# A four-layer graph network on one core: the two attention passes run their engines one step apart, node-id work moves into the relation pass, and ScalarE makes every other quad of one-hots

## The edit

1. **Engines one step apart** (`steps` in place of `slots`). In step q PE turns quad q+2 and fetches quad q+1 (before: q+1 and q), so DVE's score of q uses a fetch of the step before. DVE makes the one-hot of q+3 (before: r+2), then adds quad q-9 (before: r-8, at the end of the step), then weights q-8, scores q, and does the link piece last. The passes run over 202 quads instead of 204.
2. **Node-id work inside the relation pass.** DVE, PE and ACT do the same operations spread over the first 88 quads of that pass, between one-hots; PE uses the eighth PSUM bank (`spare_bank`), and the one-hots of that pass lie in another ring of 7 quads (`rel_oh`) instead of 12. The addition of `be` to all scores (L1458) moves there too. POOL clears `acc` for pass 2 only after `links_set`.
3. **ScalarE makes the one-hots of odd quads in pass 3** (`odd_hot`): four ACTIVATEs `|iota - dst|`, and one `relu(1 - that)`.

The diff, cut to its core:

```diff
+REL_BUFS = 7
+SET_AT = 4
+END_AT = SET_AT + 4 * SETS + 4
+LATER = REL_BUFS + 1
...
-        def slots(body):
+        def steps(body):
 
             for i in range(BODIES + 2):
-                body(i // CHUNKS, i % CHUNKS, i < BODIES, 0 < i <= BODIES, i > 1)
+                for k in range(4):
+                    body(i, k, 4 * i + k, 0 < i <= BODIES)
 
         def field_out(copy, engine, i):
 
...
                         bass.IndirectOffsetOnAxis(ap=idx_b[:, t:t + 1], axis=0)).then_inc(quad_in[q % QUADS], 16)
 
             for n, table, ring in ((2, gat_table, gat_ring), (3, kv_table, kv_ring)):
-                if n == 3:
+                if n == 2:
+                    pool.wait_ge(links_set, 1)
+                else:
                     pool.wait_ge(acc_used, 1)
                 nc.gpsimd.memset(acc[:, :, :], 0.0).then_inc(added, 2 * HALF)
                 for i in range(2):
...
+                def turn_out(q):
+                    act.wait_ge(tr_done, at_turn[ph] + q + 1)
+                    nc.scalar.activation(oht_ring[:, q % 2, :, :], psT[:, q % 2, :, :], ACT.Copy).then_inc(oht_rdy, 1)
+                def odd_hot(q):
+                    if q >= QUADS:
+                        act.wait_ge(agg, at_agg[ph] + QUAD * (q + 1 - QUADS))
+                    for j in range(QUAD):
+                        t = q * QUAD + j
+                        ins = nc.scalar.activation(span_oh[:, q % QUADS, j, :], iota[:, :], ACT.Abs,
+                                                   bias=dst_local[:, t:t + 1], scale=-1.0)
+                    ins.then_inc(apart_rdy, 1)
+                    act.wait_ge(apart_rdy, q // 2 + 1)
+                    nc.scalar.activation(span_oh[:, q % QUADS, :, :], span_oh[:, q % QUADS, :, :], ACT.Relu,
+                                         bias=ones[:, 0:1], scale=-1.0).then_inc(odd_rdy, 1)
+                def body(i, k, q, linking):
+                    done = at_chunk[ph] + i
+                    if linking and k == 3:
+                        act.wait_ge(diff_turned, done)
+                        nc.scalar.activation(ex((i - 1) % CHUNKS),
+                                             link_bank[:, 64:64 + P].rearrange("p (t h) -> p t h", h=HEADS),
+                                             ACT.Exp, scale=-1.0).then_inc(ex_rdy, 1)
+                    if q + 2 < NQ_FULL:
+                        turn_out(q + 2)
+                    if n == 3 and k % 2 == 0 and q + 3 < NQ_FULL:
+                        odd_hot(q + 3)
+                    if linking and k == 2:
+                        act.wait_ge(diff_rdy, done)
+                        nc.scalar.activation(rescale[:, 1:2], rescale[:, 0:1], ACT.Exp, scale=-1.0)\
+                            .then_inc(rescale_exp, 1)
+                if n == 3:
+                    odd_hot(1)
+                turn_out(0)
+                turn_out(1)
+                steps(body)
...
-                def turn(q, r):
-                    pe.wait_ge(oh_rdy, q + (at_oh[ph] + 1))
+                def turn(q):
+                    if n == 2:
+                        pe.wait_ge(oh_rdy, at_oh[ph] + q + 1)
+                    elif q % 2 == 0:
+                        pe.wait_ge(oh_rdy, at_oh[ph] + q // 2 + 1)
+                    else:
+                        pe.wait_ge(odd_rdy, q // 2 + 1)
                     for j in range(QUAD):
-                        ins = nc.tensor.transpose(psT[:, r % 2, j, :], span_oh[:, r % QUADS, j, :], ident)
+                        ins = nc.tensor.transpose(psT[:, q % 2, j, :], span_oh[:, q % QUADS, j, :], ident)
                     ins.then_inc(tr_done, 1)
+                def fetch(q, blocks):
+                    pe.wait_ge(oht_rdy, at_oht[ph] + q + 1)
+                    pe.wait_ge(quad_rdy, at_quad[ph] + q - 1)
+                    for j in range(QUAD):
+                        ins = nc.tensor.matmul(psG[:, q % 2, j, 0:width], oht_ring[:, q % 2, j, :], rows(blocks[j]),
+                                               start=True, stop=True)
+                    ins.then_inc(got, 1)
 
...
+                def body(i, k, q, linking):
+                    done = at_chunk[ph] + i
+                    if linking and k == 0:
+                        pe.wait_ge(quad_rdy, at_quad[ph] + min(q, NQ_FULL))
+                        pe.wait_ge(diff_rdy, done - 1)
+                        nc.tensor.transpose(turn_bank[:, 0:P], sc_ring[:, (i - 1) % CHUNKS, :], ident).then_inc(sc_turned, 1)
+                    if q + 2 < NQ_FULL:
+                        turn(q + 2)
+                    if q + 1 < NQ_FULL:
+                        if k == 3:
+                            held["blocks"] = blocks_of(ENG.PE, 0, QUAD * (q + 1), BODY)
+                        at = QUAD * ((k + 1) % 4)
+                        fetch(q + 1, held["blocks"][at:at + QUAD])
+                    if 0 <= q - 8 < NQ_FULL:
+                        if k == 0:
+                            held["places"] = blocks_of(ENG.PE, 64, QUAD * (q - 8), BODY, QUAD - 1)
+                        sum_quad(q - 8, held["places"][QUAD * k:QUAD * k + QUAD])
...
+                turn(0)
+                turn(1)
+                fetch(0, held["blocks"][0:QUAD])
+                steps(body)
...
                 if q % QUAD == 0:
                     blocks = blocks_of(ENG.PE, 0, QUAD * q, BODY)
+                    if 0 <= q - SET_AT < 4 * SETS:
+                        turn_ids((q - SET_AT) // 4)
+                    if 0 <= q - END_AT < 20:
+                        spread_ends((q - END_AT) // 4)
...
                     ins = nc.tensor.matmul(block_sums[:, bass.ds(blocks[QUAD * (q % QUAD) + j], 1), :],
-                                           span_oh[:, q % QUADS, j, :], row_ring[:, (QUAD * q + j) % SPAN, :],
+                                           rel_oh[:, q % REL_BUFS, j, :], row_ring[:, (QUAD * q + j) % SPAN, :],
...
-                def body(g, c, a_, b_, c_):
...
-                    if c_:
...
-                        if a_:
...
-                            hot(g * QUADS + (r + 2), r + 2)
-                        if c_:
...
-                            V.tensor_tensor(rows, rows, ex.rearrange("p s (h o) -> p s h o", o=1)
-                                            .to_broadcast([P, QUAD, HEADS, HD]), ALU.mult).then_inc(wgt_rdy, 1)
-                        if a_:
...
-                            score(g, r, sc_ring[:, c, QUAD * HEADS * k:QUAD * HEADS * (k + 1)])
-                        if b_:
-                            pieces[k](ch, c - 1)
-                        if c_:
...
-                            add_quad(g * QUADS + (r - 8), bases[k])
-                    if b_ and c_:
...
+                held = {}
+                def body(i, k, q, linking):
+                    if q + 3 < NQ_FULL and (n == 2 or k % 2 == 1):
+                        if q + 3 >= QUADS:
+                            dve.wait_ge(agg, at_agg[ph] + QUAD * (q + 4 - QUADS))
+                        hot(q + 3)
+                    if 0 <= q - 9 < NQ_FULL:
+                        if k == 1:
+                            held["bases"] = blocks_of(ENG.DVE, 96, (i - 2) * (QUAD + 1), QUAD, NBX - QUAD)
...
+                        add_quad(q - 9, held["bases"][(k - 1) % 4])
+                    if k == 0 and i > 2:
+                        scale_first(i - 2, blocks_of(ENG.DVE, 96, (i - 3) * (QUAD + 1) + QUAD, 1)[0])
+                    if 0 <= q - 8 < NQ_FULL:
...
+                        V.tensor_tensor(rows, rows, ex.rearrange("p s (h o) -> p s h o", o=1)
+                                        .to_broadcast([P, QUAD, HEADS, HD]), ALU.mult).then_inc(wgt_rdy, 1)
+                    if q < NQ_FULL:
+                        dve.wait_ge(got, at_got[ph] + q + 1)
...
+                        score(q, sc_ring[:, i % CHUNKS, QUAD * HEADS * k:QUAD * HEADS * (k + 1)])
+                    if linking:
+                        pieces[k](i - 1)
...
+                at = q - LATER
+                if 0 <= at - SET_AT < 4 * SETS and q % 4 == 0:
+                    compare_ids((at - SET_AT) // 4)
+                if at == END_AT - 3:
...
+                if 0 <= at - END_AT < 20 and q % 4 == 0:
...
+                    dve.wait_ge(tile_ends, i + 1)
+                    V.tensor_copy(to, spare_bank[0:HEADS, 0:to.shape[1]]).then_inc(ends_copied, 1)
+                if at == END_AT + 20:
+                    set_links()
+                if at == END_AT + 24:
+                    V.tensor_tensor(sc_t, sc_t, rep(be[:], T), ALU.add)
+                if q >= REL_BUFS:
+                    dve.wait_ge(agg, at_agg["1"] + QUAD * (q - REL_BUFS + 1))
+                V.tensor_tensor(rel_oh[:, q % REL_BUFS, :, :], rep(iota[:, :], QUAD),
                                 bc(dst_local[:, QUAD * q:QUAD * q + QUAD], P), ALU.is_equal).then_inc(oh_rdy, 1)
```

304 lines of the change are left out of this document (123 added, 181 removed).

## The program it belongs to

```python
# layer 0: graph convolution; sums go to the edges' SOURCE nodes
agg = segment_sum(edge_weight[:, None] * (h @ W0)[dst], src)
x0  = h + relu(batchnorm(agg + bias) * gamma + beta)
# layer 1: one weight matrix per relation
out = segment_sum((h @ w_rel)[src, edge_type], dst)
# layer 2: graph attention, 8 heads of 16
alpha = leaky(x_src . a_src + x_dst . a_dst)      # per edge and head
alpha = exp(alpha - max(segment_max(alpha, dst), 0)[dst]) / segment_sum(...)
out = segment_sum(x[src] * alpha, dst)
# layer 3: transformer attention, 8 heads of 16, with an edge bias
score = sum(Q[dst] * K[src]) / 4 + (edge_attr @ We + be)
prob  = exp(score - segment_max(score, dst)[dst]) / segment_sum(...)
x = x + segment_sum(prob * V[src], dst) @ Wo + bo
```

## Where the time went without the edit

| | us |
|---|---|
| median of 3 runs (5731.12 to 5798.65) | 5755.76 |
| the profiled execution | 5805.98 |
| its span | 5804.2 |
| PE busy | 3228.5 (56%) |
| DVE busy | 2541.6 (44%) |
| ACT busy | 546.8 (9%) |
| POOL busy | 3304.0 (57%) |
| mean granted TensorE clock, share of full speed | 0.68 |

### Profiler output for the unedited kernel

The page is one execution under the profiler, slowest core; times in us unless marked ns, Lnnn a source line. Parts: engine busy times, 40 slices in busy tenths (PEclk is TensorE's granted clock), DMA queues, the critical chain, the costliest instruction groups (busy, mean ns, idle before and its releaser), DMA issues.

```text
span 5804.2 us, 57697 instructions
## 1 busy us (share of the span) xinstructions
PE 3228.5 (56%) x17853; PEld 2785.6 (48%) x17853; DVE 2541.6 (44%) x5832; ACT 546.8 (9%) x1141; POOL 3304.0 (57%) x3283
## 2 busy tenths in 40 slices
PE   6633333333785333333346777888864566666666
PEld 5533333333682222232235666666753555555555
DVE  7722222222662111111124555555553666667675
ACT  2200010100001000000001111111111111111111
POOL 2266666666104666666645666666624666666661
PEclk6576666666896555555556666666666888888887
DMA  3311111111553111111111111111102222222221
GB/s 110 125 46 46 44 43 43 43 43 44 182 194 118 46 47 45 47 46 47 46 44 39 47 47 45 47 47 46 47 23 74 84 80 82 80 81 80 80 84 37
DMA packets 162116, 377.36 MB, mean 65 GB/s; under 512 B 59963, under 2 KB 72132, under 8 KB 160892
## 3 DMA queue, kind: packets, MB, share of 16 engines
q0 software_dynamic: 118656, 276.72, 16.5%
q1 hardware_dynamic: 38706, 94.06, 4.5%
q10 hardware_dynamic: 4474, 2.92, 0.2%
HBM read 292.49 MB, written 83.61 MB: 65 GB/s over the span
## 4 chain that ended last, share of the span: by engine, by line
PE 33%; another core or an unknown queue 22%; issue 20%; DVE 19%; DVEq 2%; DMA 2%; POOL 1%; ACTq 0%; ACT 0%; POOLq 0%; SPq 0%
PE banks L823 6%; PE banks L1006 6%; PE banks L799 5%; PE banks L979 3%; PE banks L783 3%; PE banks L789 2%; DVE work L1604 2%; DVE work L1601 2%; PE banks L953 2%; DVE work L1161 2%; DVEq L1025 2%; DVE arena L1067 2%; DVE arena L1034 1%; PE banks L772 1%
## 5 line engine op out<-in xcount | busy, mean ns | idle before, releaser
L599 POOL DMA_INDIRECT work<-rel_table,idx_b x808 | 787.5, 975 | 682.3 <-DMA rel_table<-work 325.1
L613 POOL DMA_INDIRECT work<-kv_table,idx_a x808 | 825.1, 1021 | 556.0 <-PE banks L789 247.2
L613 POOL DMA_INDIRECT work<-gat_table,idx_a x808 | 822.0, 1017 | 477.8 <-issue 222.0
L583 POOL DMA_INDIRECT msgs<-work,idx_a x808 | 807.7, 1000 | 434.6 <-issue 230.6
L1006 PE MATMUL banks<-work,arena 128*128 128x128 f32 x1616 | 409.6, 371 | 750.8 <-issue 695.2
L1006 PEld LDWEIGHTS banks<-work,arena 128*128 128x128 f32 x1616 | 334.1, 270 | 826.6 <-issue 826.0
L799 PE MATMUL banks<-work,arena 128*128 128x136 f32 x3264 | 643.2, 358 | 57.5 <-DVE work L1161 45.8
L799 PEld LDWEIGHTS banks<-work,arena 128*128 128x128 f32 x3264 | 584.1, 259 | 128.7 <-issue 113.8
L943 PE MATMUL banks<-ident_w,arena 128*128 128x128 f32 x824 | 186.6, 369 | 755.8 <-DVE arena L1034 523.0
L1559 DVE TENSOR_TENSOR arena<-iota,dst_local 128x512 f32<-128x512 f32 x202 | 136.2, 695 | 986.5 <-remote 804.7
L1450 DVE TENSOR_TENSOR work<-banks,arena 128x512 f32<-128x512 f32 x204 | 140.8, 690 | 919.8 <-remote 772.5
(11 more groups left out here) (297 smaller groups left out, 4506.8 us busy)
## 6 DMA issues: line engine op xcount, KB each, us to landing
work<-msgs SPq DMA_DIRECT2D x101, 516.0 KB, 4.6
msgs<-work,idx_a POOLq DMA_INDIRECT x808
work<-rel_table,idx_b POOLq DMA_INDIRECT x808
work<-gat_table,idx_a POOLq DMA_INDIRECT x808
work<-kv_table,idx_a POOLq DMA_INDIRECT x808
rel_table<-work SPq DMA_DIRECT2D x25, 512.0 KB, 2.6
attr<-in_edge_attr SPq DMA_DIRECT2D x50, 250.0 KB
rec<-work SPq DMA_DIRECT2D x1, 6400.0 KB, 18.5
```

Source lines behind the costliest of these rows:

```text
L583: nc.gpsimd.indirect_dma_start(msgs, bass.IndirectOffsetOnAxis(ap=idx_a[:, t:t + 1], axis=0), msg_ring[:, t % SPAN, :], None, bounds_check ...
L599: nc.gpsimd.indirect_dma_start(row_ring[:, t % SPAN, :], None, rel_table, bass.IndirectOffsetOnAxis(ap=idx_b[:, t:t + 1], axis=0)).then_in ...
L613: nc.gpsimd.indirect_dma_start(ring[:, t % SPAN, :], None, table, bass.IndirectOffsetOnAxis(ap=idx_a[:, t:t + 1], axis=0)).then_inc(quad_i ...
```

## Measured

Change in run time: -3.6%.

The changed kernel takes **5561.44 us** (median of 4 runs, 5553.16 to 5568.27) where the kernel before takes 5775.32 in the same job: a ratio of 0.9638, 95% interval 0.957 to 0.9706. That is 214 us less, against a forecast of 205.

The account below looks back on a forecast made before the run. POOL was taken as close to the bound, held by waits for landings and PE's sums; -46 - 124 - 17 - 33 + 15 = -205 us from the 5756 us median gave 5551 us, 8 in 10 between 5440 and 5705.

Parts of the forecast that it names:

- Part 1 takes the loop off the path: Attention passes: score uses a fetch made a step before, so its 120.5 us wait goes and PE and DVE overlap.
- The pace behind it: Attention passes at POOL's landing-held relation pace, 5.67 plus 0.19: 5.86 and 5.85 us per quad, -46 and -124 us.
- The ends: End of each attention pass: two quads fewer at 4.25 us between the last additions, -17 us.
- Part 3 at nothing: Pass 3: one-hots moved to ScalarE relieve DVE, already under POOL's pace, so counted 0.
- the gain: Before the relation pass: with node-id work gone, the first message sum starts sooner, -33 us.
- the price: Relation pass: moved node-id work slows POOL, +15 us, between 0 and all 31.
- One sign: Attention passes: a pass still waiting over 150 us for sums would prove the steps wrong.
- the first: Rival, attention passes: POOL never held, 5.29 and 5.30 us per quad, total 5339 us; chance 0.13.
- the half gain: Rival, attention passes: link round trips still hold PE in some steps, -85 - 35, total 5636 us; chance 0.15.
- the falling clock: Rival, attention passes: PE drops to the lower clock and bounds at 6.31 us per quad, total 5725; chance 0.13.
- ScalarE's cover: Rival, pass 3: ACT's one-hots are not covered or something else fails, +160 at most, total 5711; chance 0.03.
- The fourth: Rival, attention passes: late landings, affected quads cost 7.41 us; on half of them total 5847, slower; chance 0.06.

Follow-up runs that it names:

- e1: Changed kernel with node-id work back ahead of the message sums and VectorE making every one-hot, so engines one step apart alone; 5603.72 us, ratio 0.968.
- e4: Changed kernel with only two of the four gathers of each quad issued in both attention passes; 5049 us.
- e8: Changed kernel without the relation pass's matmuls, PE only waiting and raising the count; 5477 us.
- e5: Changed kernel with POOL clearing a spare 128x512 tile after every fourth gather of both attention passes; 5518.72 us, ratio 0.9645.
- e3: Changed kernel with VectorE making every one-hot in pass 3 too, none on ScalarE; 5579.81 us, ratio 0.9622.
- e11: Changed kernel with ScalarE making the one-hots of every other quad in the first attention pass as well; 5521 us.
- e2: Changed kernel with the node-id work and the addition of be back ahead of the message sums; 5610.35 us, ratio 0.9686.
- the first group: The runs e1 to e4, made on one chip, where the kernel before took 5802.6 us.
- e10: Changed kernel with POOL clearing a spare 128x512 tile after every fourth gather of the relation pass alone; 5543 us.

## Afterwards

### Why the prediction was right, step by step

- **Part 1 takes the loop off the path: right.** The 120.5 us of the score's wait for its fetch are gone, and e1 shows that this part alone brings both passes to 5.95. e4 shows how much room it made: without POOL's full rate the loop runs at 4.6 to 4.8.
- **The pace behind it: right in size, wrong in its reason.** 5.86 was forecast, 5.93 and 5.94 came: -136 us instead of -170. The prediction took the relation pass's 5.67 as the pace where landings hold POOL. They don't: e8 waits for none, and the score, whose wait for a landing was said to grow, has no wait at all; what it waited for before was PE's fetch, also in the 117.1 us called "remote". What the relation pass showed was PE held up while gathers are issued in a row, and the attention passes ran into something that looks the same; so the row was the right one to lean on, for a reason that the prediction didn't have. That part of the hit is luck. The 0.19 us added for a dearer instruction has no standing: POOL's instruction fell from 1026 to 979 ns in pass 3, and e5 added 0.5 us of work per quad, and neither moved the pace. Why the limit is 5.9 there and 5.7 in the relation pass stays open.
- **The ends: mis-sized.** -17 forecast for two quads less in each pass, -67.5 measured. In the tails POOL no longer issues, so they run at the loop's pace, and that is what part 1 changed: in pass 2, 12 additions 3.30 us apart (4179.16 to 4215.42) against 14 at 4.45 (4255.17 to 4312.98). The step priced the quads that were dropped by the earlier trace rows and left the others at their old price.
- **Part 3 at nothing: right** (e3, and e11 in the other pass).
- **Part 2: the gain right** (-34.7 for -33, 35 in e2, 22 by e1), **the price not more than forecast** (2.6 in this pair, 14 in the first group, for 15). The gather beside the 6.95 us addition still takes 6.57 us, so VectorE does shut POOL out there, as the Trainium skill (SBUF — State Buffer, Who interferes with whom) has it; but its rule with every microsecond charged, 31, is not what the pass paid. e10 shows why: most of what POOL loses there comes out of its waits (70 us more work, 7 us more time).
- **What was to show it.** The paces, the clock and the sum after the scatter came as named. Not so: waits of 98 and 50 us for PE's sums where under 50 was said, the relation pass at 1147 us, just under its 1150, and landings before the score, which came to nothing instead of growing. One sign said that the steps would be wrong: a pass that still waits over 150 us for sums. Since the "remote" waits of POOL are for sums too, it came true, with 162 and 184 us. Before it was 174 and 262. The sign was badly chosen rather than the step broken: with half of the gathers (e4) the same steps run at 4.6 to 4.8.
- **The rivals.** POOL is still held 162 and 184 us, so the first is out; the half gain, the falling clock and ScalarE's cover did not come. The fourth was seen in small: each head takes 82 us for 48 gathers that POOL could issue in 60, but for PE's late results and not for late landings: before the score at 3018.42 above, the wait for the rows was over 24 us earlier.

The terms that were too large (34 us in the passes, up to 12 in the price) and the one too small (50 us at the ends) offset each other; part of the near hit is that. The rest is which runs are compared: the stretches of the profiled pair come to 241 us, 36 more than forecast, the medians to 214.

### What to carry to other kernels

A pace that several quite different stretches share is likely a limit of its own, and the nearest such row can be a good forecast before its cause is known; here it was, by some luck. To tell whether an engine's instructions set a pace, give it more of them: work that vanishes in its waits was never on the path. And before a wait is called a landing, look at what the waiting instruction can wait for: here the addition, which reads no transferred data, stood under the same label.
